# Attention values issued in two halves of the queries, around the next step's fourth score

**Profile.** The page is one execution under the profiler, slowest core; times in us unless marked ns, Lnnn a source line. Parts: engine busy times, 40 slices in busy tenths (PEclk is TensorE's granted clock), DMA queues, the critical chain, the costliest instruction groups (busy, mean ns, idle before and its releaser), DMA issues. The chain is left out here.

```text
span 2320.2 us, 38099 instructions
## 1 busy us (share of the span) xinstructions
PE 2103.8 (91%) x14223; PEld 721.9 (31%) x14223; DVE 1812.4 (78%) x2237; ACT 1705.0 (73%) x3432; POOL 318.7 (14%) x579
## 2 busy tenths in 40 slices
PE   5899899979999999999997958799999999999886
PEld 3332222233222222222226834422222222222375
DVE  6667898728799999999933469588999999998233
ACT  4677788875888888888892523568888888888643
POOL 3211110124000000000003164410000000000122
PEclk9999999999999999999997979899999999999888
DMA  2000000000001000000011100000100000001011
GB/s 68 2 2 2 2 2 1 2 1 1 1 1 42 1 2 1 1 1 1 1 37 50 34 12 1 1 1 1 42 1 2 1 1 1 1 1 36 7 56 54
DMA packets 39203, 27.75 MB, mean 12 GB/s; under 512 B 5005, under 2 KB 35706, under 8 KB 39034
## 3 DMA queue, kind: packets, MB, share of 16 engines
q1 hardware_dynamic: 36986, 21.28, 3.2%
q0 software_dynamic: 2048, 4.20, 0.6%
HBM read 16.88 MB, written 7.86 MB: 11 GB/s over the span
## 5 line engine op out<-in xcount | busy, mean ns | idle before, releaser
L844 DVE TENSOR_REDUCE MX<-PS 128x2 f32<-128x1024 f32 (+2 forms) x1344 | 1526.0, 1181 | 152.5 <-PE PS L772 102.5
L899 ACT ACTIVATE AR<-PS 128x512 f32<-128x512 f32 (+2 forms) x2688 | 1346.9, 592 | 170.9 <-PE PS L792 169.7
L772 PE MATMUL PS<-KT,QT 64*128 64x512 bf16 (+3 forms) x2688 | 836.6, 377 | 30.8 <-DVE MX L844 25.0
L792 PE MATMUL PS<-QT,KT 64*128 64x512 bf16 (+2 forms) x2688 | 802.2, 374 | 57.5 <-ACT AR L899 13.0
L805 PE MATMUL PS<-AR,V 128*9 128x512 f32 (+3 forms) x5376 | 682.5, 579 | 5.4 <-ACT AR L899 2.7
L792 PEld LDWEIGHTS PS<-QT,KT 64*128 64x128 bf16 x2688 | 203.8, 94 | 798.7 <-ACT AR L899 632.2
L772 PEld LDWEIGHTS PS<-KT,QT 64*128 64x128 bf16 x2688 | 191.2, 93 | 257.7 <-DVE MX L844 229.5
L712 PE MATMUL PS<-AR,W2S 128*128 128x512 bf16 x576 | 140.5, 381 | 2.3 <-DVE AR L687 1.6
L805 PEld LDWEIGHTS PS<-AR,V 128*9 128x9 f32 x5376 | 80.1, 88 | 159.3 <-issue 134.6
L863 POOL CAST MP<-NM 128x16 bf16<-128x16 f32 x48 | 9.5, 197 | 769.9 <-DVE NM L851 763.1
L890 POOL TENSOR_TENSOR XH<-AR,RC 128x128 f32<-128x128 f32 x48 | 19.4, 405 | 663.0 <-PE PS L792 563.8
(11 more groups left out here) (202 smaller groups left out, 1429.3 us busy)
## 6 DMA issues: line engine op xcount, KB each, us to landing
W2S<-in_L_ffn_W_dram SPq DMA_DIRECT2D x16, 256.0 KB, 4.5
QT<-in_L_ffn_W_dram SPq DMA_DIRECT2D x2, 2048.0 KB, 8.1
AR<-slot_in_dram SPq DMA_DIRECT2D x12, 256.0 KB, 4.1
slot_out_dram<-AR SPq DMA_DIRECT2D x48, 64.0 KB, 1.5
slot_in_dram<-QT SPq DMA_DIRECT2D x1, 1536.0 KB, 7.5
QT<-AR SPq DMA_DIRECT2D x96, 6.0 KB
X<-in_L_attn_a_x_dram SPq DMA_DIRECT2D x4, 256.0 KB, 3.8
out_dram<-X SPq DMA_DIRECT2D x1, 1024.0 KB, 5.1
```

The source lines that it names most:

```text
L772: ins = pe.matmul(dst, q, k, start=True, stop=not diagonal)
L792: pe.matmul(dst[:, lo:CHUNK], k, q, start=True, stop=True).then_inc(s["filled"], 1)
L844: dve.tensor_reduce(mx_[:, i % 2, tt, 2 * pair:2 * pair + 2, part], src, AX.X, ALU.max).then_inc(s["max"], 1)
L899: act.activation(dst, bank(bank_of[n])[:, lo:CHUNK], ACT.Exp, scale=SCALE).then_inc(s["drained"], 1)
```

**Starting point.**

- time, median of 3 runs: 2325.07 us
- profiled execution, its own time: 2321.88 us
- span of the profile: 2320.2 us
- PE (matmul) busy: 2103.8 us, 91%
- DVE busy: 1812.4 us, 78%
- ACT busy: 1705.0 us, 73%
- L844 DVE maxima, 1344: 1526.0 us
- L899 ACT exponentials, 2688: 1346.9 us
- L805 PE values, 5376: 682.5 us

**Computes.**

```python
attn = jnp.einsum('bhqd,bhkd->bhqk', Q, K) * SCALE
attn = jnp.where(causal, attn, -jnp.inf)      # the first attention alone
attn = jax.nn.softmax(attn, axis=-1)
out = jnp.einsum('bhqk,bhkd->bhqd', attn, V)
```

**Modification.** The values of a step are issued as two products over 256 queries each instead of one over 512: queries 0 to 255 between the second unit's head 1 and score 3 of the next step, queries 256 to 511 where the whole was. The steps listed in `whole` (first and last of a group, and those with a causal mask) keep the one product in its old place. The semaphore that counts the values is raised after the second half.

```diff
+        whole = [st for st in range(n_steps) if st in start or st + 1 in start or st in masks]
...
-        def pe_values(pe, st):
+        def pe_values(pe, st, first, end):
+
             i, kt = steps[st]
             b, g = groups[i]
-            lo = lowest(st)
+            first = max(first, lowest(st))
...
             for h in range(QUAD):
-                ins = pe.matmul(ACC[32 * h:32 * h + E1, lo:CHUNK], v1_[:, kt, QUAD * g + h, :], pr[:, h, lo:CHUNK],
+                ins = pe.matmul(ACC[32 * h:32 * h + E1, first:end], v1_[:, kt, QUAD * g + h, :], pr[:, h, first:end],
                                 start=kt == 0, stop=kt == keys[b] - 1)
-            ins.then_inc(s["pv"], 1)
+            if end == CHUNK:
+                ins.then_inc(s["pv"], 1)
...
                         pe_scores(pe, st, 2)
                         if second is not None:
                             pe_unit(pe, second, (1,))
+                        if st and st - 1 not in whole:
+                            pe_values(pe, st - 1, 0, CHUNK // 2)
                         pe_scores(pe, st, 3)
                         if second is not None:
                             pe_unit(pe, second, (0,))
                         if st:
-                            pe_values(pe, st - 1)
+                            pe_values(pe, st - 1, 0 if st - 1 in whole else CHUNK // 2, CHUNK)
                     elif st == n_steps:
-                        pe_values(pe, st - 1)
+                        pe_values(pe, st - 1, 0, CHUNK)
```

**Forecast.** It took filling and reduction of the second maxima buffer to bound the step at 2.51 to 2.56 us, above 2.37; +62, -16 and +4 us made about +50 us, so 2375 us, range 2335 to 2405.

**Outcome.** New time over old: 1.0387, so slower.

The time went from 2324.93 us to 2413.99 us (medians of four executions each), a ratio of 1.0387 (95% interval 1.0369 to 1.0405): slower by 89 us. The profiled execution has a span of 2411.6 us (before 2320.2) at nearly the same granted clock (0.968, before 0.967).

A forecast was written before the change was run, and what follows sets the result against it.

The forecast's parts named there:

- The main cause: Second maxima unit in steady steps: half of the values between its heads lengthens its buffer's loop above 2.37 us.
- the size of that loop: Second maxima unit's filling, reduction and handover back to TensorE: terms summing to 2.51 to 2.56 us a step.
- +0.16 us a step: Growth claimed for some 390 steps of the later passes with two full maxima units, +62 us together.
- the gains that were to be set against it: About 58 split steps with one maxima unit or none: up to 0.27 us gained each, -16 us together.
- The causal pass: First attention pass, 84 split steps, with narrower units among them: claimed to add a few us, say +4.
- +62, -16 and +4 us: Claimed changes: 390 later-pass steps with two full units, about 58 with one or none, and the causal pass.
- the loop of score 0, its exponential, score 3 and the values: Steady steps before the change: claimed as the limit at 2.37 us, about 1.9 with half of the values out.
- The prediction's way to a faster kernel: Second unit's fill does not bind; VectorE's pace sets 2.28 us a step, about 2275 us; faster by over 0.2%: 0.16.

**Why the prediction had the right side and too small a size.**

**The main cause was named and is shown.** The prediction said that half of the values between the two heads of the second maxima unit would lengthen the filling of its buffer, so that filling and reduction become the loop that sets the step. They do: the steady step went from 2.37 to 2.61 us, and the kernel from 2324.93 to 2413.99 us. With that half moved ahead of score 2, out of the filling, and nothing else changed, the kernel took 2255.17 us with a step of 2.26 us; with the whole values between the heads, unsplit, 2599.98 us with a step of 3.04. With the reductions cut to half of the keys, the changed kernel took 2222.19 us, while the kernel before took 2300.68 us and kept its step.

**The first step that failed: the size of that loop.** The prediction put the loop at 2.51 to 2.56 us, with 0.49 for the half of the values and 1.17 to 1.22 for the reduction, and went on with +0.16 us a step. The changed kernel's timeline has

| from | to | us |
|---|---|---|
| first head 1034.67 | values 1034.98 | 0.31 |
| values 1034.98 | score 3 and second head 1035.53 | 0.55 |
| second head 1035.54 | its end | 0.39 |
| its end | reduction 1035.99 | 0.06 |
| reduction | its end, one after an idle time | 1.23 |
| its end 1037.22 | next first head 1037.28 | 0.06 |

which is 2.60 of the 2.61 us: +0.24 a step. Two terms were low. The half took 0.55 us and not half of 0.97. Two halves that each stand between scores take 1.10 us together, while the whole took 0.97 before the change (1002.44 to 1003.41), as two halves did that were issued one right behind the other after score 3; so a second place between scores costs some 0.13 us here. And the reduction took 1.23 us, a little over the upper end of the range given to it; one with an idle time before it, from VectorE's timeline of the changed kernel near 1700 us:

```profile
1697.70 1.23 DVE L849 TENSOR_REDUCE MX<-PS 128x2 f32<-128x1024 f32 x1 [0.25 <-PE PS L775]
```

The count of such steps went the other way. The prediction took 390 of them in the second and third attention pass; at +0.24 they would give 94 us, and these two passes grew by 78 outside their last 20 steps. In the middle of them a group of 16 steps went from 39.29 to 42.03 us. By the starts of score 0, twelve of its fourteen split steps grew by 0.23 or 0.24 us, and two about the change of a group became 0.04 and 0.05 shorter.

**The second step that failed: the gains that were to be set against it.** The prediction took 16 us off for some 58 steps with one maxima unit or none. In each of the same two passes the last 20 steps, behind the last reduction, have no unit. In the third pass they took 47.9 us before (2131.1 to 2179.0) and 48.3 after (2222.9 to 2271.2); the second pass has the same two lengths. Taking half of the values out of the loop of scores and exponentials gave nothing there. ScalarE was nearly filled in them before the change too: busy for 45.3 of the 47.9 us, and for 45.5 of the 48.3 after. It set the pace of the last eight steps, as ScalarE's timeline shows, first of the kernel before and then of the changed one:

```profile
2162.74 15.76 ACT L899 ACTIVATE AR<-PS 128x512 f32<-128x512 f32 x32
...
2254.76 15.89 ACT L904 ACTIVATE AR<-PS 128x512 f32<-128x512 f32 x32
```

These are 32 exponentials without a gap, 1.97 us a step before and 1.99 after, while the prediction's gain of up to 0.27 us started from 2.37. The next block's first matmuls are woven into the other twelve steps; what held each of those was not separated.

**The causal pass** was put at +4 us and grew by 9.4. There some split steps did get shorter, from 2.37 to 2.17 us, but those that grew outweighed them; which units stand in each was not traced. So the prediction's +62, -16 and +4 us became +78, +1 and +9: too small by 16, 17 and 5 us.

**The account of the kernel before fits the runs.** The prediction took the loop of score 0, its exponential, score 3 and the values, at 2.37 us, for the limit. The step stood at 2.38 when the reductions were halved, and fell to 2.26 once the values were split clear of the heads. That it is ScalarE for which score 3 waits rests on the trace alone (0.27 us at 1002.12 in the kernel before); no run changed the exponentials or their banks. The prediction's way to a faster kernel, with VectorE's own pace of 2.28 us a step as the limit and 2275 us, did not come with the change; the run with the half placed earlier took that way, at 2.26 us and 2255.17. The place of the half alone decides between the two.

The Trainium skill says under "Optimization Strategy" of Perfetto Trace Analysis that a gap that repeats on the engine that should be saturated can mean too few buffers. The trace agrees in kind: the 0.25 us of VectorE before every second reduction is a wait for one of two buffers to be filled. No run had a third buffer. Under "Identifying the Most-Contended Engine" it says that this is the engine with the highest occupancy, and to improve it first; TensorE's headroom it judges not by its matmuls' busy time but by the arithmetic done against the peak and by the share of weight loads. Here the measurement decides otherwise: from 900 to 1150 us before the change VectorE was busy 96% and weight loads 22%, which points to VectorE, and reductions over half of the keys left the steady step as it was, at 2.38 us.

The Trainium skill also says in TensorE: Matmul & The Clock Gate, "Step-by-step: what each phase is for", that matmuls stay in program order, while weight loads may be pulled ahead. The trace agrees on the order: the second head at 1035.54 starts only after the half issued before it at 1034.98, though it needs none of its results.

**What to carry to other kernels.**

Before work is moved on an engine that issues in order, list the loops that close once a step: for each buffer, fill, latency, use and handover back. Work placed inside a fill is added to that buffer's loop in full. A move of the half by one score and one head decided here between +89 and -69 us. Which loop limits is found by shortening one member: reductions over half of the keys changed nothing in the steady steps of the kernel before, and took 0.43 us off a step of the changed one. And a gain is priced from the pace that its own steps had before: the last eight steps of a pass, which have no units, ran at ScalarE's pace already, at 1.97 us and not at 2.37.

**What the runs showed that was not expected.**

- Splitting the values' float32 product, which runs in four groups of columns of the array, costs nothing where the halves follow each other (0.97 us for 16 matmuls of 256 queries as for 8 of 512), and some 0.13 us a step where each half stands between scores (2 x 0.55 us).
- With the half moved ahead of score 2, reductions that followed each other without a gap started 1.13 us apart and lasted 1.21 us each; after an idle time one lasts 1.22 to 1.23 us. So each starts before the one ahead of it has ended, and a chain through a single reduction pays more than VectorE's pace says.
